# The last eight experts on their 160 places instead of on every token

## What was changed

The routing is as before, but its result is an expert's place number (1 to 160, or 0) and gate for each token and expert. From the place numbers VectorE builds matrices of ones and zeros (`put`), and products with them gather each expert's 160 tokens (`take`). The first layer works on 160 columns. The second layer turns the result to rows: places 1 to 128 (`main`) and places 129 to 160 (`rest`), the rests of four experts in one bank. Place numbers and gates are turned, stored to DRAM and read back to all partitions (`pgb`); from them VectorE builds the matrices with the gates that scatter the rows back to the tokens' columns (`back`, `back_rest`), added up over all experts in PSUM. Routing weights are loaded during the stage before; products that nobody reads (`keep_busy`) stand beside the router; the turning, the addition to x and the store of the output, in two halves, are in the same stage. `routed_mlps` keeps one caller and loses its options.

```diff
-def rows_to_columns(nc, name, src, dst_cols, ident):
+def rows_to_columns(nc, name, src, dst_cols, ident, early=None):
...
+        if early is not None:
+            @block.sync
+            def _(sp):
+                early(sp)
...
-def routed_mlps(nc, name, x_cols, I, router, w1, b1, w2, b2, func, top, capacity, c_scratch, dst, C, early=None):
+def routed_mlps(nc, name, x_cols, I, router, w1, b1, w2, b2, func, c_scratch, dst, C, early=None):
...
+class DispatchLoads:
+    def __init__(self, nc, ctx, life):
+        def sb(n, shape):
+            return ctx.enter_context(nc.sbuf_tensor("dispatch_" + n, shape, F32))
+        self.router, self.bias = sb("router", [P, E]), sb("bias", [E, 1])
+        self.small_in = life.sem("dispatch_small_in")
+    def start(self, sp, I, pre):
+        sp.dma_start(self.router[:, :], I[pre + "router_w"]).then_inc(self.small_in, 16)
+        sp.dma_start(self.bias[:, :], column(I[pre + "router_b"], E)).then_inc(self.small_in, 16)
+    def wait(self, eng):
+        eng.wait_ge(self.small_in, 32)
+def dispatched_mlps(nc, name, x_cols, x_rows, I, pre, loads, CAP, slots, y0, X, out, C):
...
+    w1, b1, w2, b2 = (I[pre + n] for n in ("w1", "b1", "w2", "b2"))
+    FCH = w1.shape[2] // P
+    OVER = CAP - P
+    GROUPS = ((0, 1, 2), (3, 4, 5), (6, 7))
+    STACK = P // OVER
+    assert OVER == 32
...
+        pgb = st.sb("pgb", [P, E, 2, NT, P])
+        lt = pgb[0:E, E - 1, 0, :, :].rearrange("p t n -> p (t n)")
+        put = st.sb("put", [P, NT, E, CAP])
+        taken = st.sb("taken", [P, E, CAP])
+        inner = st.sb("inner", [P, 2, FCH, CAP])
+        o_main, o_rest = st.sb("o_main", [P, 2, D]), st.sb("o_rest", [P, 2, D])
+        rest = st.sb("rest", [P, 2, NT, P])
...
+        def group_of(e):
+            return e // 3
+        def stack_of(e):
+            return e // STACK, slice(e % STACK * OVER, e % STACK * OVER + OVER)
+        @block.sync
+        def _(sp):
+            for e in range(E):
+                sp.dma_start(w1s[:, e, :], w1[e, :, :]).then_inc(w_in[e], 16)
+                sp.dma_start(b1s[:, e, :], b1[e, :, :]).then_inc(w_in[e], 16)
+                sp.dma_start(w2s[:, e, :, :], w2[e, :, :].rearrange("(c p) n -> p c n", p=P)).then_inc(w_in[e], 16)
+                if e == 2:
+                    sp.dma_start(b2b[:, :, :], dram_view(b2, 0, [[0, P], [D, E], [1, D]])).then_inc(b2b_in, 16)
+            sp.wait_ge(turned_in, 1)
+            sp.dma_start(slots, pgT[:, :]).then_inc(stored, 16)
+            sp.wait_ge(stored, 16)
+            for e in range(E):
+                sp.dma_start(pgb[:, e, :, :, :], dram_view(slots, e * P, [[0, P], [E * P, 2 * NT], [1, P]]))\
+                    .then_inc(pg_in[e], 16)
+            for h in range(B):
+                sp.wait_ge(rows_ready, h + 1)
+                sp.dma_start(out[h * N:(h + 1) * N, :].rearrange("(t p) d -> p t d", p=P), X[:, h * TPB:(h + 1) * TPB, :])\
+                    .then_inc(out_in, 16)
+            sp.wait_ge(out_in, 32)
+        @block.tensor
+        def _(pe):
+            def take(g, t):
+                bank = 6 + g % 2
+                width = len(GROUPS[g]) * CAP
+                if t == 0 and g == 2:
+                    pe.wait_ge(taken_in, 1)
+                pe.wait_ge(put_ready, g * NT + t + 1)
+                last = pe.matmul(ps[:, bank, 0:width], x_rows[:, t, :], put[:, t, GROUPS[g][0]:GROUPS[g][-1] + 1, :],
+                                 start=t == 0, stop=t == NT - 1)
+                if t == NT - 1:
+                    last.then_inc(group_out, 1)
+            def up(e):
+                pe.wait_ge(taken_in, group_of(e) + 1)
+                pe.wait_ge(w_in[e], 48)
+                if e > 0:
+                    pe.wait_ge(up_in, e * FCH)
+                for f in range(FCH):
+                    at = f % 2 * (N // 2)
+                    last = pe.matmul(ps[:, f // 2, at:at + CAP], w1s[:, e, f * P:(f + 1) * P], taken[:, e, :],
+                                     start=True, stop=True, skip_group_check=True)
+                    if f % 2 == 1:
+                        last.then_inc(up_out, 1)
+            def down(e):
+                k, rows = stack_of(e)
+                pe.wait_ge(up_in, (e + 1) * FCH)
+                if e > 0:
+                    pe.wait_ge(main_in, e)
+                if e >= STACK:
+                    pe.wait_ge(rest_in, e - STACK + 1)
+                for f in range(FCH):
+                    last = pe.matmul(ps[:, 2, 0:D], inner[:, e % 2, f, 0:P], w2s[:, e, f, :], start=f == 0,
+                                     stop=f == FCH - 1)
+                last.then_inc(main_out, 1)
+                for f in range(FCH):
+                    last = pe.matmul(ps[rows, 3, 0:D], inner[:, e % 2, f, P:CAP], w2s[:, e, f, :], start=f == 0,
+                                     stop=f == FCH - 1, skip_group_check=True, tile_position=(0, rows.start))
+                last.then_inc(rest_out, 1)
+            def back(e):
+                pe.wait_ge(main_in, e + 1)
+                pe.wait_ge(back_ready, e + 1)
+                for h in range(B):
+                    last = pe.matmul(ps[:, 4 + h, :], o_main[:, e % 2, :],
+                                     pgb[:, e, 0, h * TPB:(h + 1) * TPB, :], start=e == 0, stop=False,
+                                     skip_group_check=True)
+                last.then_inc(back_done, 1)
+            def back_rest(k):
+                pe.wait_ge(rest_in, (k + 1) * STACK)
+                pe.wait_ge(rest_ready, (k + 1) * STACK)
+                for h in range(B):
+                    last = pe.matmul(ps[:, 4 + h, :], o_rest[:, k, :],
+                                     rest[:, k, h * TPB:(h + 1) * TPB, :], start=False, stop=k == 1,
+                                     skip_group_check=True)
+                    if k == 1:
+                        last.then_inc(all_out, 1)
+            loads.wait(pe)
+            for h in range(B):
+                pe.matmul(ps[0:E, 3 + 4 * h, :], loads.router[:, :], x_cols[:, h * N:(h + 1) * N], start=True, stop=True)\
+                    .then_inc(lt_out, 1)
+            keep_busy(pe, ps[:, 0, :], C, 4)
+            pe.wait_ge(lt_in, 2)
+            for t in range(NT):
+                last = pe.transpose(L[:, t, :], lt[:, t * P:(t + 1) * P], C.ident[0:E, 0:E])
+            last.then_inc(logits, 1)
+            keep_busy(pe, ps[:, 0, :], C, 14)
+            pe.wait_ge(mask_ready, 1)
+            pe.matmul(cnt, C.upto[:, :], oh2[:, :, :], start=True, stop=True)
+            pe.matmul(tot, C.ones[:, :], oh2[:, :, :], start=True, stop=True).then_inc(counted, 1)
+            keep_busy(pe, ps[:, 0, :], C, 5)
+            for t in range(NT):
+                take(0, t)
+                if t == 4:
+                    pe.wait_ge(places_ready, 1)
+                    pe.transpose(ps[:, 2, 0:P], pg[:, :, :, :].rearrange("p k t e -> p (k t e)"), C.ident[:, :])\
+                        .then_inc(turned, 1)
+            for t in range(NT):
+                take(1, t)
+            up(0)
+            for t in range(NT):
+                take(2, t)
+            for e in range(E):
+                if e + 1 < E:
+                    up(e + 1)
+                if e > 0:
+                    back(e - 1)
+                if e == STACK:
+                    back_rest(0)
+                down(e)
+            back(E - 1)
+            back_rest(1)
+            for h in range(B):
+                pe.wait_ge(cols_ready, h + 1)
+                for t in range(h * TPB, (h + 1) * TPB):
+                    last = pe.transpose(ps[:, h, t % TPB * P:(t % TPB + 1) * P], y0[:, t * P:(t + 1) * P], C.ident[:, :])
+                last.then_inc(rows_out, 1)
...
+            act.wait_ge(turned, 1)
+            act.activation(pgT[:, :], ps[:, 2, 0:P], ACT.Copy).then_inc(turned_in, 1)
+            for g in range(2):
+                act.wait_ge(group_out, g + 1)
+                act.activation(taken[:, 3 * g:3 * g + 3, :], ps[:, 6 + g, 0:3 * CAP], ACT.Copy).then_inc(taken_in, 1)
+            for e in range(E):
+                if e == 2:
+                    act.wait_ge(group_out, 3)
+                    act.activation(taken[:, 6:8, :], ps[:, 6, 0:2 * CAP], ACT.Copy).then_inc(taken_in, 1)
+                act.wait_ge(w_in[e], 48)
+                if e > 1:
+                    act.wait_ge(rest_out, e - 1)
+                for f in range(FCH):
+                    act.wait_ge(up_out, 2 * e + f // 2 + 1)
+                    at = f % 2 * (N // 2)
+                    act.activation(inner[:, e % 2, f, :], ps[:, f // 2, at:at + CAP], ACT.Gelu, bias=b1s[:, e, f:f + 1])\
+                        .then_inc(up_in, 1)
...
+            def place_matrix(g, t):
+                es = GROUPS[g]
+                shape = [P, len(es), CAP]
+                dve.tensor_tensor(put[:, t, es[0]:es[-1] + 1, :], number[:, None, :].to_broadcast(shape),
```

(173 more changed lines are left out.)

## The program it belongs to

```python
# B, T, D = 2, 512, 128; N = 1024; E = 8; TOP_K = 2; CAPACITY_FACTOR = 1.25; hidden width 512
def _L3_ffn_ref(x, router_w, router_b, w1, b1, w2, b2):
    D_MODEL = 128
    D_HIDDEN = 512
    N_EXPERTS = 8
    TOP_K = 2
    CAPACITY_FACTOR = 1.25
    B, T, D = x.shape
    N = B * T
    E = N_EXPERTS
    capacity = max(1, math.ceil(N / E * CAPACITY_FACTOR))
    x_flat = x.reshape(N, D)
    logits = x_flat.astype(jnp.float32) @ router_w + router_b
    gates = jax.nn.softmax(logits, axis=-1)
    _, topk_idx = jax.lax.top_k(gates, TOP_K)
    expert_mask = jax.nn.one_hot(topk_idx, E, dtype=jnp.int32).sum(1)
    pos = jnp.cumsum(expert_mask, axis=0) - 1
    expert_mask = expert_mask * (pos < capacity)
    valid = expert_mask > 0
    pos_c = jnp.where(valid, pos, capacity)
    e_idx = jnp.broadcast_to(jnp.arange(E), (N, E))
    dispatched = x_flat[:, None, :] * valid[:, :, None].astype(x.dtype)
    buf = jnp.zeros((E, capacity + 1, D), x.dtype).at[e_idx.ravel(), pos_c.ravel()].add(dispatched.reshape(N * E, D))
    buf = buf[:, :capacity]
    h = jax.nn.gelu(jnp.einsum('ecd,edh->ech', buf, w1) + b1[:, None, :], approximate=False)
    out = jnp.einsum('ech,ehd->ecd', h, w2) + b2[:, None, :]
    pos_g = jnp.minimum(pos_c, capacity - 1)
    gathered = out[e_idx, pos_g]
    weights = (gates * valid).astype(x.dtype)
    y = jnp.einsum('ned,ne->nd', gathered, weights)
    return y.reshape(B, T, D)
```

## Where the time went without the edit

| | us |
|---|---|
| time before, median of 3 (lowest, highest) | 2311.59 (2309.07, 2314.17) |
| the profiled execution, its own time | 2310.52 |
| span of the profiled execution | 2308.7 |
| TensorE busy in the span (all products) | 1969.1 (85%) |
| VectorE, ScalarE, GpSimd busy | 1210.5, 984.4, 687.7 |
| 2178 to 2301: TensorE busy, mean granted clock | 117.91 of 123.00, 0.99 |
| the last two `add_columns` additions on VectorE start | 2302.47, 2303.32 |
| the store of the output is issued | 2304.28 |

### Profiler output for the unedited kernel

One profiled execution on the slowest core, in us unless ns is written; L12 is line 12 of the kernel. 1 busy time (PEld: TensorE's weight loads), 2 busy tenths in 40 slices (PEclk: granted clock), 3 DMA queues, 4 the chain that ended last, 5 costly groups with the idle time before them and its releaser, 6 DMA issues. The chain is left out here.

```text
span 2308.7 us, 33650 instructions
## 1 busy us (share of the span) xinstructions
PE 1969.1 (85%) x10772; PEld 1076.5 (47%) x10772; DVE 1210.5 (52%) x3367; ACT 984.4 (43%) x2474; POOL 687.7 (30%) x761
## 2 busy tenths in 40 slices
PE   3799879987998866899488889979898797799898
PEld 2455535544564333456245634435455453455543
DVE  4677547746755554674754641154435343777311
ACT  1466236625644221664223524334434342566233
POOL 0177100007843200873030021134223140376011
PEclk8799979998999997899798989989979988899999
DMA  2730020003300001320100014000000004300220
GB/s 52 183 68 1 5 75 1 1 12 108 92 21 2 18 4 36 101 70 1 29 9 11 2 34 133 1 6 2 15 10 6 16 8 84 103 2 1 73 76 10
DMA packets 86027, 85.56 MB, mean 37 GB/s; under 512 B 23314, under 2 KB 62898, under 8 KB 85874
## 3 DMA queue, kind: packets, MB, share of 16 engines
q1 hardware_dynamic: 85874, 83.70, 12.9%
HBM read 82.96 MB, written 16.42 MB: 43 GB/s over the span
## 5 line engine op out<-in xcount | busy, mean ns | idle before, releaser
L117 ACT ACT_TABLE_LOAD x40 | 51.3, 1283 | 228.4 <-PEq L90 228.3
L801 ACT ACTIVATE l0b_at_S<-l0b_at_S,l0b_at_nmax 128x513 f32<-128x513 f32 (+3 forms) x128 | 71.2, 557 | 54.3 <-DVE l0b_at_nmax L845 38.5
L801 ACT ACTIVATE l1b_at_S<-l1b_at_S,l1b_at_nmax 128x513 f32<-128x513 f32 (+3 forms) x128 | 71.1, 556 | 54.1 <-DVE l1b_at_nmax L845 39.4
L801 ACT ACTIVATE l0c_at_S<-l0c_at_S,l0c_at_nmax 128x513 f32<-128x513 f32 (+3 forms) x128 | 71.1, 556 | 46.3 <-DVE l0c_at_nmax L845 30.4
L801 ACT ACTIVATE l3b_at_S<-l3b_at_S,l3b_at_nmax 128x513 f32<-128x513 f32 (+3 forms) x128 | 71.1, 556 | 45.7 <-DVE l3b_at_nmax L845 32.1
L801 ACT ACTIVATE l0a_at_S<-l0a_at_S,l0a_at_nmax 128x512 f32<-128x512 f32 (+3 forms) x128 | 71.0, 555 | 43.7 <-DVE l0a_at_nmax L845 43.6
L845 DVE CUSTOM_DVE_ANT_0 l0b_at_S<-l0b_at_psS,l0b_at_S,l0b_nnull 128x512 f32<-128x512 f32 (+3 forms) x128 | 65.0, 546 | 45.3 <-PE l0b_at_psS L735 33.5
L845 DVE CUSTOM_DVE_ANT_0 l1b_at_S<-l1b_at_psS,l1b_at_S,l1b_nnull 128x512 f32<-128x512 f32 (+3 forms) x128 | 65.0, 546 | 45.1 <-PE l1b_at_psS L735 33.6
L677 POOL TENSOR_TENSOR l0b_at_S<-l0b_at_bias,mask_bk 128x1024 f32<-128x1024 f32 (+1 forms) x64 | 87.8, 1406 | 0.0
L677 POOL TENSOR_TENSOR l1b_at_S<-l1b_at_bias,mask_bk 128x1024 f32<-128x1024 f32 (+1 forms) x64 | 87.8, 1405 | 0.0
L677 POOL TENSOR_TENSOR l3b_at_S<-l3b_T,mask_bf 128x1024 f32<-128x1024 f32 (+1 forms) x64 | 87.7, 1405 | 0.0
(11 more groups left out here) (1133 smaller groups left out, 4909.5 us busy)
## 6 DMA issues: line engine op xcount, KB each, us to landing
bias_copies_l0c<-bias_table_l0c SPq DMA_DIRECT2D x1, 5112.0 KB, 27.3
bias_copies_l0a<-bias_table_l0a SPq DMA_DIRECT2D x1, 5112.0 KB, 29.0
bias_copies_l3b<-bias_table_l3b SPq DMA_DIRECT2D x1, 5112.0 KB, 28.8
l0c_T<-bias_copies_l0c SPq DMA_DIRECT2D x4, 1024.0 KB, 9.1
l0a_T<-bias_copies_l0a SPq DMA_DIRECT2D x4, 1024.0 KB, 8.5
l0b_at_bias<-in_fside_16xSxS SPq DMA_DIRECT2D x16, 256.0 KB, 3.7
l1b_at_bias<-in_fside_16xSxS SPq DMA_DIRECT2D x16, 256.0 KB, 3.8
l2f_w<-in_L_ffn_W SPq DMA_DIRECT2D x16, 256.0 KB, 4.2
```

Source lines behind the costliest of these rows:

```text
L117: act.activation(st.sb(f"table_{func.name}{n}", [P, 1])[:, :], x, func, scale=0.0)
L801: act.activation(x, x, ACT.Exp, bias=nmax[:, s % 2, qt, h:h + 1], scale=-1.0, accum_out=rsum[:, s % 2, qt, h:h + 1]).then_inc(probs, 1)
```

## A guess before measuring

TensorE was taken to set the last expert stage's pace: 14 us routing, 63 us products with waits and 6 us tail make 83 us against 132, a gain of 49, so 2264 us, range 2251 to 2283.

## Timing with the edit

The edit hardly moved the run time (-0.45%).

| | before | after |
|---|---|---|
| median (lowest to highest), 5 runs each | 2309.09 (2308.70 to 2314.17) us | 2300.67 (2298.96 to 2301.43) us |
| ratio, 95% interval | | 0.9955 [0.9944, 0.9966] |
| the profiled execution's span | 2308.7 us | 2297.2 us |
| last expert stage to the end of the span | 2176.39 to 2308.7, 132.3 us | 2174.76 to 2297.2, 122.4 us |

The kernel is faster by 0.45%, 8 us where 48 were forecast (2311.59 to 2264). The stage took 122.4 us, not 83.

What follows compares the result with a forecast made beforehand.

Steps and rivals of the forecast that it cites:

- 110 us of full products: Last expert stage before the change: 128 products of 512 columns, 0.86 us each, 110 us, all dropped by the change.
- the price of the broadcast: Place-number broadcasts in the last expert stage: 16,384 packets at 52 ns, 53 us, ending near 75 us, could add 5 us.
- The start: Broadcasts in the last expert stage were to begin about 22 us into the stage.
- The old mean: Old stage's DMA: 21.1% of 16 engines over 136 us for 8,912 packets, 52 ns each, applied to the broadcasts.
- a rival: Broadcast packets take over 100 ns each, last matrix lands after 125 us: about 2320 us; slower had chance 0.03.
- The rest of the sum: Last expert stage: 14 us routing, 63 us products with waits, 6 us tail, 83 us against 132.
- the routing ahead of the first gather: Start of the last expert stage: some 14 us without expert work, with earlier router load, counting and first place matrix.
- all products with their waits: TensorE's gathering, both layers and scattering in the last expert stage, with waits between engines: about 63 us.
- the tail behind them: End of the last expert stage: copy, turn, add and half a store, about 6 us.
- the products alone: TensorE in the last expert stage: gathering 17, first layer 9, second layer 15, scattering 17, together 58 us.
- the 5 us allowed for waits: Waits between engines in the last expert stage, raising the products from 58 to about 63 us.

## Looking back

### Why the prediction was wrong

It said that the change makes the kernel about 48 us faster (2264 us, range 2251 to 2283), because 110 us of full products give way to about 63 us of gathering, small products and scattering. It became 8 us faster (2300.67 us, ratio 0.9955 [0.9944, 0.9966]).

**The main cause.** The place numbers and gates are read from DRAM by all 128 partitions, in 16,384 pieces of 512 bytes that all partitions share and that lie 4 KB apart. These loads took 77.9 us, at 108 GB/s, with the DMA engines busy 55.7% of the time, and the loop over the experts went at their pace: VectorE waited 53.7 us for them before it could build its matrices, and TensorE 26.8 us for VectorE. With the table laid out so that a partition reads one piece of 8 KB, the same bytes took 22.6 us and the kernel 2261.80 us (ratio 0.9786 [0.9765, 0.9807]): 39 us were lost there. In the two profiled executions the last expert stage took 122.4 us and 84.1 us. Of these 38 us, TensorE stood idle for 27, and for 12 it ran the same 290 records of products longer (73.4 us against 61.8), at a granted clock of 0.81 to 0.86 in place of 0.99; 2 of these 12 us fell in the first gathers, before the loads began.

The cause is the sharing and the 4 KB together. With the rows of the shared table padded, so that the pieces lie 6 KB apart, the loads took 41.4 us; with 512-byte pieces 4 KB apart that no two partitions share, 31.3 us; the stage was then 84 to 86 us instead of 122.4.

**The step that failed** is the price of the broadcast: 16,384 packets at 52 ns, a mean over the old stage's transfers of other kinds, 53 us from about 22 us into the stage, ending near 75 us and adding perhaps 5 us. The start was right (22.6 us). The pace was 76 ns, and the last packet landed 100 us into the stage. The old mean mixed sizes: in the trace before, the 512-byte packets of the weights took 29 ns each, each partition's own, and the 4 KB packets of the old broadcast 188 ns. So 52 ns was too high for small packets as such, which run at 31 ns with a source of their own (31.3 us x 16 / 16,384), and it said nothing on small pieces that all partitions share; that it lies between the two paces is luck. The prediction named a rival, in which these packets take over 100 ns each and the last matrix lands late. That is the path that came true, at 76 ns, which is enough to leave the range; but their being small, to which the rival put it, is not the reason, as the own pieces show.

The Trainium skill, page "DMA: Bandwidth & Descriptors", section "Latency and other measured facts", gives copies between DRAM tensors, with the partitions' rows 512 KiB to 8 MiB apart, 207 down to 103 GB/s, and says that 4 KiB of padding on the pitch of 4 MiB restored the rate. No run here has such a pitch between partitions; in these runs padding helped as well, at 4 KB between the pieces of one partition (108 to 203 GB/s), but only where the partitions share the source (own pieces: 268 and 267 GB/s). The Trainium skill, same page, section "Specifications", gives 512 bytes as the least transfer for the full rate. The runs agree in part: own pieces of 512 bytes ran at 268 GB/s and packets of 2 KB no faster, at 261, but the shared 8 KB pieces ran at 371 GB/s and the shared 512-byte pieces 4 KB apart at 108.

**The rest of the sum held.** With the table in one piece the stage took 84.1 us, against 83 forecast: the routing ahead of the first gather 14.1 us (forecast 14), all products with their waits 60.6 us (63), the tail behind them 9.4 us (6). In part the errors cancelled: the products alone, forecast at 58 us, filled the 60.6 us without a gap, and the 5 us allowed for waits weren't needed. In the tail, 62 clears of semaphores stand in the trace of GpSimd, one every 71 ns, 4.4 us up to the end of the span; the store stage that ended the kernel before owned one semaphore, and this term was left out.

**What it also missed** is a coupling: VectorE waits for the next expert's broadcast before it moves the present expert's result out of PSUM. With only that order turned round, 17.7 us instead of 21.6 followed the last landing, about 4 us less, and the kernel took 2296.30 us (ratio 0.9940 [0.9920, 0.9960], which overlaps that of the change). With fast loads this wait is gone: VectorE's 2.6 us of matrices per expert fit under TensorE's 4.9.

Why the DMA engines stand idle when the pieces are shared, and why 4 KB apart is worse than 6 KB, no trace here shows; that stays open, and so does whether still other pitches would reach the 31.3 us.

### What to carry to other kernels

Price a broadcast from DRAM by its layout, not by bytes or packets alone: store the data so that what a partition reads is one contiguous piece (22.6 us here instead of 77.9), and where that can't be done, try another distance between the pieces (6 KB instead of 4 KB gave 41.4 us; no other was tried). Don't price packets by a mean over transfers of several sizes and sources. If the DMA engines of a stretch are half idle while its loads are late, look at where the packets read from, and not at their number alone. On an engine that works in order, put what frees another engine ahead of what waits for a transfer.

### What the runs showed of the hardware

- 512-byte packets are cheap with a source of their own: 16,384 of them in 31.3 us, against 32.2 us for the same bytes in 2 KB packets.
- One shared piece of 8 KB, read by all 128 partitions, was the fastest form: 371 GB/s. Sharing as such isn't slow; 512-byte pieces of the same table, 4 KB apart, gave 108 GB/s and 6 KB apart 203.
- The same products cost more when TensorE had waited: with the slow loads the granted clock was 0.83 in the mean of the loop, and a scatter of four records after 4.89 us of idling took 3.58 us, nearly all of it at a granted clock of 0.50 (1.2 GHz); with fast loads, and no gap before it, it took 1.88 us, at a granted clock of 1.00 (2.4 GHz).
- The loads with sixteen 512-byte pieces to a partition, side by side in DRAM for neighbouring partitions, went out as packets of 2 KB. The second-layer weights, side by side in the same way but with four pieces to a partition, went out as 4,096 packets of 512 bytes in the same run. When pieces are joined stays open; an experiment on the packet size has to look at the packets.
